# Attention over groups of four heads instead of whole batches, with one copy of K, before a mixture of experts

### What is the reference?

```python
q = rope((xn @ Wq + bq).reshape(B, T, 16, 16).transpose(0, 2, 1, 3))
k, v = rope(xn @ Wk + bk), xn @ Wv + bv
att = softmax(where(causal, einsum('bhqd,bkd->bhqk', q, k) / 4, -inf))
x = x + einsum('bhqk,bkd->bhqd', att, v).transpose(0, 2, 1, 3).reshape(B, T, 256) @ Wo + bo
xn = layernorm(x)
w = softmax over the top 2 of (xn @ Wr + br)
x = x + sum_e w[e] * (gelu(xn @ W1[e] + b1[e]) @ W2[e] + b2[e])
```

### Which lines change?

A step still has forty second-pass banks, but everything is now ordered by groups of four heads (11 first-pass banks, 10 second-pass banks). The first pass runs 16 banks ahead of the second, across the batch boundary; the maxima of each group are split, transposed, copied and written by themselves (`split_maxima`, `max_rows`, `evac_mT`, `maxima_in`), and the second pass waits for them at each group. The weighted values of a batch's last group come in the next step, and the counting part of the routing two steps later. The rotation, split and normalisation instructions are put between the banks. The masked copy KS of K for the first pass goes: both passes read KK, the first pass with 96 of its rows. In the second pass the causal mask is added after the scores, to the diagonal blocks alone, where a matmul over the whole bank wrote it first. The stacking copies go part by part, with two semaphores instead of four.

```diff
+LEAD = 5
-        KS = [sb(f"KS{s}", [P, T], F32R) for s in range(2)]
-        nsplit = sb("nsplit", [P, QT, 2 * H], F32R)
-        mT = sb("mT", [2 * H, T], F32R)
+        nsplit = sb("nsplit", [P, GROUPS, QT, 8], F32R)
+        mT = sb("mT", [8, T], F32R)
...
+        def banks_of(s, par, a, g, k):
+            at = T_BANKS * g + k
+            for n in range(UNIT_BANKS + LEAD + UNIT_BANKS * at // T_BANKS,
+                           UNIT_BANKS + LEAD + UNIT_BANKS * (at + 1) // T_BANKS):
+                if n < S_BANKS:
+                    yield s, par, n
+                elif a:
+                    yield s + 1, 1 - par, n - S_BANKS
...
# SyncE
+            def maxima_in(b, par, g):
+                sp.wait_ge(mt_sb, GROUPS * b + g + 1)
+                for r in range(4):
+                    sp.dma_start(QQ[par][96 + r:97 + r, 2 * g:2 * g + 2, :].bitcast(F32),
+                                 mT[2 * r:2 * r + 2, :].bitcast(F32)).then_inc(m_in, 16)
-            def step(s, par, a, d, _):
+            def step(s, par, a, d, d2, ln):
+                maxima_in(s, par, 1)
                 if a:
                     stack(s + 1, 1 - par, 0)
                     stack(s + 1, 1 - par, 1)
+                maxima_in(s, par, 2)
                 if d:
-                    store(s - 1)
+                    store_x2(s - 1)
+                maxima_in(s, par, 3)
+                if d:
+                    store_xn2(s - 1)
                 if a:
-                    maxima_in(s + 1, 1 - par)
+                    maxima_in(s + 1, 1 - par, 0)
...
# GpSimd
                 if a:
                     rope_all(s + 1)
-                    add_bo(s + 1)
-                if d:
-                    rsqrt(1, s - 1)
+                if d2:
+                    scatter_ids(s - 2)
                 if ln:
                     rsqrt(0, s + 2)
                 if d:
-                    scatter_ids(s - 1)
+                    rsqrt(1, s - 1)
+                if a:
+                    add_bo(s + 1)
...
# ScalarE
+                        if k == 8:
+                            if g < GROUPS - 1:
+                                evac_mT(s, g + 1)
+                            elif a:
+                                evac_mT(s + 1, 0)
...
                         exp_bank(s, g, k)
...
# VectorE
-                for one in range(2):
-                    dve.tensor_scalar(KS[one][:, :], khl[:, :].bitcast(F32), cst[:, C_SA + one:C_SA + one + 1], None,
-                                      ALU.mult).then_inc(ks_s, 1)
...
+            def step(s, par, a, d, d2, ln):
                 for g in range(GROUPS):
                     for k in range(T_BANKS):
+                        for b, p, n in banks_of(s, par, a, g, k):
+                            maxima(b, n)
+                            if n % UNIT_BANKS == UNIT_BANKS - 1:
+                                split_maxima(b, n // UNIT_BANKS)
+                        at = (g, k)
...
+                        if a and at == (0, 4):
+                            turn(s + 1, 0, 0, P)
+                        if a and at == (0, 5):
+                            turn(s + 1, 1, 2, 96)
+                        if a and at == (0, 6):
+                            add_one(s + 1, 0, 0, P)
+                            split_q(s + 1, 0, 0)
+                        if a and at == (0, 7):
+                            turn(s + 1, 2, 1, P)
+                        if a and at == (0, 8):
+                            add_one(s + 1, 1, 2, 96)
+                        if a and at == (1, 0):
+                            split_k(s + 1, 1 - par)
+                        if a and at == (1, 1):
+                            add_one(s + 1, 2, 1, P)
+                            split_q(s + 1, 2, 1)
+                        if d and at in ((1, 2), (1, 3), (1, 5), (1, 6)):
+                            normalise(s - 1, (2, 3, 5, 6).index(k))
...
# TensorE
-                    pe.matmul(S[n % 3][:, w * i:w * i + w], QQ[par][:, h // 2, P * qt:P * qt + P],
-                              KS[h % 2][:, 0:w], start=True, stop=True)
+                    pe.matmul(S[n % 3][:, w * i:w * i + w], QQ[par][0:96, h // 2, P * qt:P * qt + P],
+                              KK[par][h % 2][0:96, 0:w], start=True, stop=True)
...
             def soft_bank(s, par, g, k):
                 n = T_BANKS * g + k
+                if k == 0:
+                    pe.wait_ge(m_in, 64 * (GROUPS * s + g) + 64)
...
-                pe.matmul(bank[:, :], identb, mask, start=True, stop=True)
                 if k < 4:
-                    last = soft_part(par, bank, 0, 4 * g + k, 0)
+                    soft_part(par, bank, 0, 4 * g + k, 0)
+                    diagonals = ((0, P),)
                 elif k < 8:
                     soft_part(par, bank, 0, 4 * g + k - 4, 1)
-                    last = soft_part(par, bank, 3 * P, 4 * g + k - 4, 3)
+                    soft_part(par, bank, 3 * P, 4 * g + k - 4, 3)
+                    diagonals = ((0, P), (3 * P, T))
                 else:
                     soft_part(par, bank, 0, 4 * g + 2 * (k - 8), 2)
-                    last = soft_part(par, bank, 2 * P, 4 * g + 2 * (k - 8) + 1, 2)
+                    soft_part(par, bank, 2 * P, 4 * g + 2 * (k - 8) + 1, 2)
+                    diagonals = ((0, P), (2 * P, 3 * P))
+                for lo, hi in diagonals:
+                    last = pe.matmul(bank[:, lo:hi], identb, cstb[:, CB_T:CB_T + P], start=False, stop=True,
+                                     skip_group_check=True)
                 last.then_inc(t_full, 1)
...
                 for g in range(GROUPS):
                     for k in range(T_BANKS):
...
+                        if a and at in ((0, 3), (0, 4), (0, 6)):
+                            project(s + 1, (3, 4, 6).index(k))
+                        if k == 7:
+                            if g < GROUPS - 1:
+                                max_rows(s, g + 1, lambda: m0_maxima(g))
+                            elif a:
+                                max_rows(s + 1, 0, lambda: m0_maxima(g))
...
+                        if k in (0, 4, 8):
+                            if g:
+                                pv(s, par, g - 1, k // 4)
+                            elif d:
+                                pv(s - 1, 1 - par, GROUPS - 1, k // 4)
                         soft_bank(s, par, g, k)
-                        if a:
-                            for n in banks_of(g, k):
-                                scores_bank(s + 1, 1 - par, n)
+                        for b, p, n in banks_of(s, par, a, g, k):
+                            scores_bank(b, p, n)
```

More of the change, by code:

```diff
@@ L275, in layer @@
         split_s = sem("split_s")
-        stack_in = [sem(f"stack_in{u}") for u in range(4)]
+        stack_in = [sem(f"stack_in{t}") for t in range(2)]
         s_full = sem("s_full")
@@ L350, in layer @@
         PARTS = ((0, 1), (2, 0), (1, 1))
[L351 to L358, removed]
+        BANKS = [bank for u in range(GROUPS) for bank in unit_banks(u)]
+        def banks_of(s, par, a, g, k):
[6 more added lines that the diff above has]
+                    yield s + 1, 1 - par, n - S_BANKS
         def blocks(eng, body):
@@ L436, in stack @@
                 sp.wait_ge(split_s, 3 * b + (1 if t == 0 else 3))
[L437 to L442, removed]
+                for part, src in ((0, qhi), (1, qhi), (2, qlo)):
+                    for g in range(4):
+                        sp.dma_start(QQ[par][32 * part:32 * part + 32, 4 * t + g, :].bitcast(F32),
+                                     src[32 * g:32 * g + 32, t, :].bitcast(F32)).then_inc(stack_in[t], 16)
+            def maxima_in(b, par, g):
[3 more added lines that the diff above has]
+                                 mT[2 * r:2 * r + 2, :].bitcast(F32)).then_inc(m_in, 16)
             def prologue():
@@ L477, in store, with last @@
                              xh[1][:, :, :]).then_inc(xn2_out, 16)
-            steps(sp, prologue, step, lambda: store(B - 1))
+            def last():
+                store_x2(B - 1)
+                store_xn2(B - 1)
+            steps(sp, prologue, step, last)
             for e in range(1, E):
@@ L630, in evac_v @@
             def evac_v(b, par):
[L631 to L637, removed]
+                act.wait_ge(v_full, b + 1)
+                if not (isinstance(b, int) and b < 2):
+                    act.wait_ge(pv_full, 3 * GROUPS * (b - 1))
+                act.activation(Va[par][:, :, 0:HD],
+                               M[1][:, 0:P].rearrange("p (i w) -> p i w", w=32)[:, :, 0:HD],
+                               ACT.Copy).then_inc(v_sb, 1)
             def exp_bank(s, g, k):
@@ L669, in prologue @@
                 evac_v(0, 0)
[L670 to L678, removed]
-                if a:
[L680 to L683, removed]
+                evac_mT(0, 0)
@@ L684, in step, with evac_mT @@
+            def evac_mT(b, g):
+                n = GROUPS * b + g
+                act.wait_ge(mt_full, n + 1)
```

(195 more changed lines are left out.)

164 lines of the change are left out of this document (58 added, 106 removed).

### What did one profiled run look like?

The page is one execution under the profiler, slowest core; times in us unless marked ns, Lnnn a source line. Parts: engine busy times, 40 slices in busy tenths (PEclk is TensorE's granted clock), DMA queues, the critical chain, the costliest instruction groups (busy, mean ns, idle before and its releaser), DMA issues.

```text
span 1222.9 us, 24430 instructions
## 1 busy us (share of the span) xinstructions
PE 1040.7 (85%) x6902; PEld 803.2 (66%) x6903; DVE 772.8 (63%) x1664; ACT 497.5 (41%) x955; POOL 408.2 (33%) x405
## 2 busy tenths in 40 slices
PE   3679889798796987979896079999999999999996
PEld 1446566464564655656554069888989898898995
DVE  5966677675776667876533555667575756656553
ACT  1024434344243343443462044554445454454552
POOL 4120111304104031040202544445554545545542
PEclk9789989998899998989998589999999999999998
DMA  7231020210201202112011132233233322321211
GB/s 228 52 131 28 16 74 3 47 42 5 70 18 29 61 3 52 36 29 61 4 35 35 52 96 60 49 93 100 39 73 65 99 43 68 73 39 31 41 32 16
DMA packets 51415, 65.02 MB, mean 53 GB/s; under 512 B 10592, under 2 KB 40098, under 8 KB 51092
## 3 DMA queue, kind: packets, MB, share of 16 engines
q1 hardware_dynamic: 35364, 46.30, 12.6%
q0 software_dynamic: 15984, 17.86, 9.0%
HBM read 33.91 MB, written 18.02 MB: 42 GB/s over the span
## 4 chain that ended last, share of the span: by engine, by line
PE 54%; DVE 16%; issue 15%; POOL 6%; DMA 4%; ACT 3%; DVEq 1%; SPq 1%; POOLq 0%; ACTq 0%
PE S L1500 12%; PE PV L1522 7%; PE S L1522 7%; PE S L1301 4%; DVE nmax L854 4%; PE PV L1352 4%; PE T L1241 4%; PE T L1331 3%; POOL expert_lists L517 3%; PE T L1318 3%; PE M L1376 2%; POOL qraw L498 2%; PE M L1241 2%; DVE qraw L798 2%; DMA out<-yrow,slot_now 2%
## 5 line engine op out<-in xcount | busy, mean ns | idle before, releaser
L645 ACT ACTIVATE prob<-T 128x512 f32<-128x512 f32 x320 | 188.8, 597 | 283.9 <-PE T L1318 282.9
L854 DVE TENSOR_REDUCE nmax<-S 128x1 f32<-128x384 f32 (+3 forms) x352 | 208.1, 634 | 76.9 <-PE S L1303 75.6
L1500 PE MATMUL S<-W,xgT 128*128 x852 | 217.1, 403 | 9.4 <-DVE xgT L1177 8.5
L1301 PE MATMUL S<-KS,Q 128*128 128x384 f32 (+3 forms) x512 | 166.9, 388 | 55.5 <-DVE nmax L854 26.9
L738 ACT ACTIVATE hTs<-hT 128x512 fp32r<-128x512 f32 x142 | 88.7, 625 | 251.3 <-DVE hT L1205 251.3
L1318 PE MATMUL T<-Q,K 128*128 128x384 f32 (+3 forms) x512 | 189.0, 439 | 0.0
L1500 PEld LDWEIGHTS S<-W,xgT 128*128 128x128 f32 x852 | 156.4, 190 | 44.7 <-issue 13.6
L587 POOL DMA_INDIRECT out<-yrow,slot_now x71 | 114.8, 1616 | 167.8 <-DVE yrow L1194 157.3
L1205 DVE TENSOR_TENSOR hT<-T,biasT 128x512 f32<-128x512 f32 x142 | 91.3, 684 | 115.9 <-PE T L1241 115.9
L1301 PEld LDWEIGHTS S<-KS,Q 128*128 128x128 f32 x512 | 105.5, 209 | 67.3 <-DVE nmax L854 34.5
L1331 PE MATMUL T<-cstb 128*128 128x512 bf16 x320 | 126.6, 396 | 11.0 <-DMA Q<-mT 9.3
(11 more groups left out here) (156 smaller groups left out, 1423.8 us busy)
## 6 DMA issues: line engine op xcount, KB each, us to landing
raw<-in_L_ffn_W SPq DMA_DIRECT2D x16, 1024.0 KB, 5.7
Q<-qhi SPq DMA_DIRECT2D x128, 64.0 KB, 2.0
xres<-in_L_attn_x SPq DMA_DIRECT2D x8, 512.0 KB, 4.6
Q<-qlo SPq DMA_DIRECT2D x64, 64.0 KB, 2.0
out<-xres SPq DMA_DIRECT2D x8, 512.0 KB, 2.9
xn_rows<-xh SPq DMA_DIRECT2D x8, 512.0 KB, 2.9
xg<-xn_rows,tok_now POOLq DMA_INDIRECT x71
out<-yrow,slot_now POOLq DMA_INDIRECT x71
```

Source lines behind the costliest of these rows:

```text
L645: act.activation(prob[:, k, :], TT[k % 2][:, :], ACT.Exp).then_inc(exps, 1)
L854: dve.tensor_reduce(nmax[:, qt, h:h + nh], S[n % 3][:, 0:nh * w].rearrange("p (h w) -> p h w", h=nh), AX.X, ALU.max, negate=True).then_inc ...
L1301: pe.matmul(S[n % 3][:, w * i:w * i + w], QQ[par][:, h // 2, P * qt:P * qt + P], KS[h % 2][:, 0:w], start=True, stop=True)
L1500: last = pe.matmul(S[c][:, :], xgT[par][rows][:, P * k:P * k + P], Wf[:, bass.ds(2 * WE * half + WE * part + F * k + 512 * c, 512)], start ...
```

### What were the times without the change?

| | before |
|---|---|
| median of three runs | 1230.98 us (1230.21 to 1231.09) |
| the profiled execution's own time | 1224.71 us |
| its span | 1222.9 us |
| mean granted TensorE clock | 0.943 |
| TensorE matmul busy | 1040.7 us (85%) |
| VectorE busy | 772.8 us (63%) |
| ScalarE busy | 497.5 us (41%) |
| GpSimd busy | 408.2 us (33%) |

### What happened to the run time?

The edit cost 2.5% of the run time.

The kernel after takes 1259.25 us (1258.1 to 1262.25) against 1230.6 us, a ratio of 1.0246 with a 95% interval of 1.0214 to 1.0279: slower by 2.5%, where faster was forecast.

A forecast was written before the change was run, and what follows sets the result against it. TensorE was taken to set the attention stage's pace, stopping at batch changes. Per batch -7 - 2.5 + 1.3 + 4 = -4.2 us, times seven -29; prologue -24, last batch +8, tail +4: net -41, 1190 us, range 1155 to 1217.

The forecast's parts named there:

- Seven idle microseconds at a batch boundary would be filled: Attention stage, TensorE waiting for the next batch's heads: most of 7 us idle would be filled, at seven boundaries.
- A late VectorE: Group's maxima chain late 5 us or more, VectorE or SyncE busy: 16 us a batch more, about 1250 us; slower 0.13.
- 2.5 us less in a batch by the diagonal masks: Second-pass masks, 64 matmuls of 128 columns instead of 40 of 512: estimated 2.5 us saved in a batch.
- 4 us a batch for the DMA chain of the maxima: Between a group's eighth bank and the next group's first: 4.6 us chain, 1 us exposed per group, 4 us a batch.
- 24 us saved in the prologue: First score to first second-pass bank, 40.8 us: needs only 16 of 44 score banks, about 24 us less.
- 4 us lost in the tail: End of the launch: routing delayed by a batch lengthens the tail, 4 us more.
- the last batch takes the moved banks back: Last batch: the 28 score banks spared in the prologue run there beside other work, 8 us more.
- 9 us for the transposes: Twelve more transposes for maxima on TensorE: about 1.3 us more in a batch.

### Why was the prediction wrong?

The main cause of the loss: the change didn't remove TensorE's waits but moved them, and behind the new ones the granted clock is halved for longer. The new ones come once a step: 5.1 us for VectorE's normalised rows and 1.9 us for the split maxima of one group. Between the first and the last second-pass matmul, a stretch of 568.5 us before and 616.2 us after, TensorE idled 78.2 us before and 80.5 us after, but its mean granted clock fell from 0.95 to 0.90, which withholds 62 us of full-speed time instead of 28. That is 34 us more, or 29 us if only the time in which TensorE was busy is counted (110 us of busy time at half clock against 52, summed over windows of 1 us), and the loss is 28.65 us (1230.6 to 1259.25 us). Counted at full clock (span times mean clock) the launch is not longer: 1222.9 x 0.943 = 1153 us before, 1256.3 x 0.914 = 1148 us after.

This was tested three ways. Useless matmuls put into the two long waits brought the clock of the stretch back to 0.95 and the kernel from 1259.25 to 1246.83 us, although 16 us of them lay on the path. Shortening the waits at their cause regained time without added work: with the split of the keys and the second half of the heads moved behind the normalisations the kernel took 1243.61 us, with the first pass run three banks further ahead 1249.32 us, and with both together 1230.43 us, level with the kernel before (1.0002, 0.9981 to 1.0022). With the first pass further ahead TensorE idled more in the stretch, 88.2 us instead of 80.5, so there the gain is clock and not waiting; with the keys moved it idled 67.9 us and the clock hardly rose. In one step compared, the same 490 matmuls were busy for 63.9 us at a clock of 1.00 and for 70.4 us at 0.90.

The moved waits are not all that lowered the clock. The diagonal masks alone, put into the kernel before, left its time as it was, 1231.19 us, with TensorE's idle time in the stretch at 80.3 us (78.2 us before): over all executions the launch counted at full clock fell by 14 us (1156 to 1142 us), and the clock withheld 15 us more (73 to 88 us). After the whole change it withholds 108 us. With both moves it is 85 us, about where the masks alone put it. So the moved waits, with the clock behind them, are what the change lost. What it saved, 13 us at full clock with both moves (1156 to 1143 us), went to the lower clock, as with the masks alone. Why the clock is lower with lighter masks no run shows, and the kernel after with the old masks wasn't run.

In the kernel after the granted clock is 0.50 behind the 5.1 us wait and behind the 1.9 us wait of a step, and 1.00 some microseconds of work later. The Trainium skill, "TensorE: Matmul & The Clock Gate", Part 1, says that the slow clock is the default and that activity releases it, and its section "HAM oscillation" describes a loop in which a recurring wait lets the clock fall each time. The trace agrees for the 5.1 us wait; the 1.9 us wait is shorter than the waits of that loop, and half clock followed it all the same.

The steps of the prediction:

- *Seven idle microseconds at a batch boundary would be filled.* This is the step that failed. Seven boundaries were to give back 49 us of idle TensorE; its idle time in the stretch went from 78.2 to 80.5 us. The waits for the stacking copies did leave the step, but VectorE's part of that work, put between the banks, now stands in VectorE's queue ahead of the normalisation, and TensorE's transposes wait for that: 32.2 us in the launch where it was 10.9 us. A second new wait, for the split maxima, is 13.5 us where it was 1.7 us.
- *A late VectorE was named as the way to the other side.* It was named at the maxima and priced at 5 us a group, 16 us a batch more than forecast; it came once a step at the normalisation, 5.1 us, and 1.9 us at one group's maxima. The 1250 us given for it don't follow from its own price: seven times 16 us are 112 us, which makes about 1300 us. That 1250 us lies near the measured time is luck.
- *The sum had only durations.* It had no term for the clock, though the granted clock fell to 0.50 behind the waits that were moved. The forecast of 1190 us was 69 us too low; the clock is some 30 us of that.
- *2.5 us less in a batch by the diagonal masks.* With that part alone the kernel before took 1231.19 us, 1.0003 of its time (0.9973 to 1.0033). TensorE's work at full clock in the stretch did fall, by 9 us or a little over 1 us a batch, but the mean clock of the profiled execution fell from 0.943 to 0.928 and took it back.
- *4 us a batch for the DMA chain of the maxima.* Too dear by far: 28 us were added for seven batches, but TensorE's matmuls waited for these writes for 5.4 us in the launch, where it was 9.3 us with the maxima of a whole batch written at once.
- *24 us saved in the prologue, 4 us lost in the tail.* Right: the second pass starts 20.3 us earlier, and the tail is 5.8 us longer. That the last batch takes the moved banks back was priced at 8 us. Not measured by itself: at full clock the whole stretch has some 16 us more of TensorE work (535.75 us busy less half of 110, against 490.31 less half of 52), in which the moved banks, the lighter masks and the added transposes lie together. As the masks alone took 9 us off, the other two come to some 25 us by estimate, where 8 us were forecast for the banks and 9 us for the transposes (1.3 us in each of seven batches).

How much of the 28.8 us that both moves regain is clock can be estimated from span and clock of all executions: the time withheld falls from 108 to 85 us, and the launch counted at full clock from 1149 to 1143 us. The useless matmuls put the clock at about 28 us (12.4 us gained and 16 us of added work carried). Still open: why the clock stays low longer behind the 1.9 us wait than behind the 5.1 us one, and why lighter masks lower it.

### What carries over to other kernels?

Before spreading work into an in-order engine's queue, ask what another engine waits for behind it: moving work ahead of a short result that TensorE needs turns a boundary wait into a wait in the middle of the step. Add up TensorE's idle time and its granted clock for the stretch, before and after; equal idle time at a lower clock is a loss of its own. Span times mean clock, kept apart from the rest of the span, shows at once whether a kernel has more to do or is granted less. Where a change removes work from TensorE and the time stays, look at the clock before looking for a hidden cost.

### What did the hardware show that was not expected?

A wait of 1.9 us, in a window of 4 us in which TensorE was busy for 2.06 us, was followed by half clock in the next two windows, with TensorE busy for 4.00 and 3.85 of 4 us. So a busy engine (by its records, which are long at half clock) did not get its clock back at once: the clock was at 1.00 again some twelve microseconds after the wait's end, within the window of 351 to 355 us. Adding useless work made a kernel faster: 1259.25 to 1246.83 us with 196 more matmuls. Taking work out made another no faster: with the masks on the diagonal blocks alone the time stayed at 1231.19 us, and the mean clock was 0.925 to 0.933 in ten executions, against 0.937 to 0.944 in thirteen without.
